# The closing stage of a Mamba and mixture-of-experts layer: factors one batch later, normalizing two and finishing three batches behind

**Trace summary.** The page is one execution under the profiler, slowest core; times in us unless marked ns, Lnnn a source line. Parts: engine busy times, 40 slices in busy tenths (PEclk is TensorE's granted clock), DMA queues, the critical chain, the costliest instruction groups (busy, mean ns, idle before and its releaser), DMA issues.

```text
span 1178.8 us, 22321 instructions
## 1 busy us (share of the span) xinstructions
PE 1047.4 (89%) x5681; PEld 798.5 (68%) x5698; DVE 642.7 (55%) x1829; ACT 552.7 (47%) x1196; POOL 771.5 (65%) x698
## 2 busy tenths in 40 slices
PE   4899999999999789994999999999998999999820
PEld 3788888887878677784667666667575667666620
DVE  2789999999999843211333344333333343343287
ACT  2888888878878634321232333233232233333132
POOL 4244446888888787775263877665565685776576
PEclk9999999999999898997999999999999999999875
DMA  9999999411112123333586999898797999997555
GB/s 330 414 414 414 415 412 326 163 68 68 69 62 74 68 90 118 129 129 136 148 178 167 204 217 228 186 218 192 163 207 159 203 215 211 196 213 151 98 185 195
DMA packets 136419, 230.86 MB, mean 196 GB/s; under 512 B 14880, under 2 KB 113312, under 8 KB 136224
## 3 DMA queue, kind: packets, MB, share of 16 engines
q1 hardware_dynamic: 94528, 168.88, 42.7%
q0 software_dynamic: 41824, 61.21, 26.3%
HBM read 91.58 MB, written 138.44 MB: 195 GB/s over the span
## 4 chain that ended last, share of the span: by engine, by line
PE 46%; issue 2%; DVE 2%; POOL 2%; ACT 1%; DMA 1%; DVEq 0%; ACTq 0%; POOLq 0%; SPq 0%
PE bank L680 28%; PE bank L972 8%; PE bank L977 6%; PE bank L683 5%; POOL x_rows L539 1%; POOL c_rs L666 1%; ACT cn L1281 0%; DVE c_st L1313 0%; DVE cacc L1594 0%; DVE fin L1603 0%; DMA xg<-x_rows 0%; DMA x_rows<-hx,slot_i 0%; DVE c_nm L1321 0%; DMA out<-fin 0%; DVE xgT L1536 0%
## 5 line engine op out<-in xcount | busy, mean ns | idle before, releaser
L623 POOL DMA_INDIRECT y_rows<-eo,rowid x220 | 341.0, 1550 | 205.2 <-issue 98.1
L680 PE MATMUL bank<-xgT,we_all 128*128 128x384 f32 (+1 forms) x1104 | 300.1, 427 | 4.0 <-DVE xgT L1536 2.6
L680 PEld LDWEIGHTS bank<-xgT,we_all 128*128 128x128 f32 x1104 | 177.6, 189 | 94.1 <-issue 8.1
L539 POOL DMA_INDIRECT x_rows<-hx,slot_i x192 | 199.9, 1041 | 58.6 <-issue 53.9
L680 PE MATMUL bank<-xT,win 128*128 128x256 f32 x640 | 151.4, 384 | 0.0
L1545 DVE TENSOR_TENSOR hid<-sg,bank 128x512 f32<-128x512 f32 x64 | 44.0, 688 | 176.1 <-PE bank L680 176.1
L680 PEld LDWEIGHTS bank<-xT,win 128*128 128x128 f32 x640 | 118.3, 193 | 14.3
L1337 DVE SCALAR_TENSOR_TENSOR acc<-bank,convp,acc 128x253 f32<-128x253 f32 (+2 forms) x288 | 116.1, 472 | 5.7 <-ACT acc L1108 5.6
L1256 ACT ACTIVATE eo<-bank,wrow 128x256 f32<-128x256 f32 x128 | 53.6, 470 | 135.8 <-PE bank L977 121.4
L972 PE MATMUL bank<-we_all,hid 128*128 128x256 f32 x440 | 106.7, 382 | 2.1 <-DVE eo L1566 2.1
L972 PEld LDWEIGHTS bank<-we_all,hid 128*128 128x128 f32 x440 | 84.1, 191 | 28.4 <-issue 2.5
(11 more groups left out here) (199 smaller groups left out, 1812.9 us busy)
## 6 DMA issues: line engine op xcount, KB each, us to landing
x_rows<-we_all SPq DMA_DIRECT2D x64, 963.0 KB, 24.7
xg<-x_rows SPq DMA_DIRECT2D x64, 481.5 KB, 3.9
we_all<-in_we SPq DMA_DIRECT2D x64, 368.0 KB, 4.3
y_rows<-we_all SPq DMA_DIRECT2D x2, 4864.0 KB, 46.2
we_all<-in_we SPq DMA_DIRECT2D x64, 128.0 KB
yb<-y_rows SPq DMA_DIRECT2D x32, 256.0 KB, 3.1
we<-in_we SPq DMA_DIRECT2D x128, 48.0 KB
xg<-x_rows SPq DMA_DIRECT2D x28, 160.5 KB, 4.1
```

The lines of the kernel that those rows point to most:

```text
L539: pool.indirect_dma_start(x_rows, bass.IndirectOffsetOnAxis(ap=slot_i[f % HRING][:, k:k + 1], axis=0), hx[f % HRING][:, k // TOPK, :], Non ...
L623: pool.indirect_dma_start(y_rows[par], bass.IndirectOffsetOnAxis(ap=idx[:, j:j + 1], axis=0), src[:, j, :], None, bounds_check=YROWS - 1, ...
L680: return nc.tensor.matmul(out, lhsT, rhs, start=first, stop=last)
```

**Timings so far.**

- time, median of 3: 1189.06 us (1188.03 to 1189.62)
- profiled execution, its own time: 1180.47 us
- its span: 1178.8 us
- first `total` of the closing stage: at 1117.5 us
- last `fin` begins: at 1173.45 us
- busy over the span: PE, DVE, ACT, POOL: 89%, 55%, 47%, 65%

**Reference program.**

```python
x = x + _layernorm(_L0_attn_ref(_layernorm(x), ...))      # Mamba-2
x = x + _layernorm(_L0_ffn_ref(_layernorm(x), ...))       # experts + shared expert

def _layernorm(x, eps=1e-05):
    m, v = mean(x), var(x)
    return (x - m) / sqrt(v + eps)
```

**Patch.** POOL makes the factors of batch `i - 1` (not `i`) before the total of batch `i + 2`, ACT normalizes batch `i - 2` (not `i - 1`) and VectorE finishes batch `i - 3` (not `i - 2`) in iteration `i`. SyncE's order is as it was.

```diff
@@ POOL
-            total(0)
-            total(1)
-            for b in range(NB):
+            def factors(b):
                 cols = bass.ts(b, TPB)
                 need(pool, "y_acc", b)
...
-                if b + 2 < NB:
-                    total(b + 2)
+
+            for i in range(-2, NB + 1):
+                if 0 <= i - 1 < NB:
+                    factors(i - 1)
+                if i + 2 < NB:
+                    total(i + 2)
@@ ACT
-                if 0 <= i - 1 < NB:
-                    normed(i - 1)
+                if 0 <= i - 2 < NB:
+                    normed(i - 2)
@@ VectorE
-            for i in range(NB + 2):
+            for i in range(NB + 3):
...
-                if 0 <= i - 2 < NB:
-                    finish(i - 2)
+                if 0 <= i - 3 < NB:
+                    finish(i - 3)
```

**After the run.** The edit cost 0.89% of the run time.

| | before | after |
|---|---|---|
| time, median of 22 runs each | 1187.38 us (1174.49 to 1191.26) | 1190.87 us (1188.69 to 1204.27) |
| after to before | | 1.0089, 95% interval 1.0063 to 1.0116 |
| span of the profiled execution | 1178.8 us | 1202.0 us |
| start of the first `total` | 1117.5 us | 1125.1 us |
| closing stage: first `total` to the end of the span | 61.3 us | 76.9 us |

By the interval the kernel became slower by 0.6 to 1.2%. The recorded ratio is not that of the two medians, which lie 3.5 us (0.3%) apart: the runs of either kernel fall in two groups some 13 us apart (1174 to 1177 and 1183 to 1191 us before, 1189 to 1194 and 1201 to 1204 us after), and a median depends on how many runs fall in each.

The account below looks back on a forecast made before the run. No engine was taken as full; late loads were to bound the closing stage. Batch pairs (11 to 14 us more), the first late load (1.5 us) and the last factors (0.7 us) made about 15 us more: 1204 us, range 1198 to 1209.

Parts of the forecast that it names:

- The loop: Closing stage: path from cacc through fin, load and total to the combine, closing over two batches, 8.2 to 8.9 us a pair.
- the five pairs: Closing stage, batches 6 to 15 taken two at a time: 11 to 14 us more in all.
- From the end of finish to the earliest combine: Closing stage: from fin's end through the issued loads and the total waiting for their data, 5.6 us.
- From cacc to the end of finish: Closing stage, VectorE: 3.34 us with c_ve held by POOL's total, or 2.6 us without.
- The sum for the stage: Closing stage: pairs, first late load and last factors together, about 15 us more.
- the first late load: Closing stage: an estimated 1.5 us more for the first load that comes late.
- the end after the last cacc, with its queued factors: End of the closing stage: last factors queue behind two earlier ones, an estimated 0.7 us more.
- making the factors a batch later: Closing stage: breaks the mutual wait of POOL's factors and VectorE's c_ve; alone saves a few tenths of a microsecond a batch.

**Why the prediction was right in its mechanism and wrong in its time.**

The main cause of the slowdown: SyncE issues the loads of batch b+5 behind the store of batch b, and the store waits for VectorE's finish of batch b (the addition of the residual), which the change puts one iteration later. The loads then come out one iteration late, and POOL's total, which adds the two loaded halves, waits for them (29.8 us in 14 waits, 6.9 in 3 before). VectorE's combine, which begins by writing `cacc`, waits for the total in turn, and the closing stage grows from 61.3 to 76.9 us. With the finish alone put back to two batches behind, the twelve batches from the cacc of batch 3 to that of batch 15 took 36.75 us as in the kernel before (36.67), against 52.10 in the changed one; with the loads alone put behind the store in the kernel before, they took 52.80.

Point by point:

- That the late finish holds the loads back and closes a loop over two batches: right. The loop was put at 8.2 to 8.9 us; the trace of the changed kernel has 8.79 us in a middle pair and 8.83 on average over the five pairs from the cacc of batch 5 to that of batch 15 (44.17 us), against 6.12 before (30.61 us).
- From the end of finish to the earliest combine, put at 5.6 us: 5.29 us (1159.09 to 1164.38). From cacc to the end of finish, put at 3.34 us with the variance step `c_ve` held back by POOL's total: 3.50 us (1155.59 to 1159.09), with `c_ve` at 1.03 us, ending 0.03 us after the total; without a total beside it, it takes 0.17 us. The Trainium skill, SBUF — State Buffer, section Terms, says that the port pair which VectorE and GpSimd (POOL) share is locked for a whole instruction and the loser fully blocks; the trace agrees as far as times go, with 1.03 us against 0.17, but no run here shows that the port pair is the reason.
- The sum for the stage, put at about 15 us: 15.6 us (76.9 - 61.3). Its terms: the five pairs 13.6 us more (put at 11 to 14), the first late load 1.9 us (the two batches ahead of the pairs; put at 1.5), the end after the last cacc, with its queued factors, 0.6 us (put at 0.7), and the first iterations 0.4 us less.
- The wait sits with the queue that issues, not with the transfer: the loads landed in 3.1 us (median) in both kernels, and left only 0.42 us after the store's issue (1159.11 to 1159.53). The Trainium skill, DMA: Bandwidth & Descriptors, section Anatomy of one DMA — SWDGE (gpsimd) path, says that DMA engines don't wait on semaphores and that any such wait happens on the issuing sequencer before dispatch. That section is on DMAs issued by GpSimd; the trace agrees for these, which SyncE issues, with loads that stood behind a waiting store and none that passed it.
- That making the factors a batch later would alone save a few tenths of a microsecond a batch: not borne out, and not settled. A batch whose data is there takes 2.84 us, 0.17 less than the 3.01 of the old order. But with the same lead of the loads as in the kernel before, the new order took 36.75 us (finish put back) and 37.57 us (loads moved ahead of the store) over the twelve batches, against 36.67: totals that come earlier wait for their data. No run had the new order with loads a further iteration ahead.
- The step that failed for the time: the sum added the 15 us to 1189.06 us, the median of three runs of the kernel before, as if the stages ahead of the closing one took equally long in the runs of both kernels, and the range of 1198 to 1209 us left them no room. Their end, the start of the first total, lies anywhere from 1112.3 to 1125.1 us in seven traces whose work is the same up to there. Of the kernel before's 22 runs 17 fell on the long side, as those three did, and its median of 1187.38 us is only 1.7 us under the base. Of the changed kernel's first 22 runs 15 fell on the short side, at 1188.69 to 1191.31 us, hence the median of 1190.87 and a measured loss of 0.89% (about 10.6 us) instead of 15. Compared by rank the shift is there: the five shortest runs of the two series average 1175.43 and 1189.25 us, the five longest 1189.61 and 1203.41, 13.8 us apart each time. A second series of the changed kernel, six runs, had its median at 1200.71 us, 1.41% over the kernel before, with no run on the short side.

No run of the changed kernel on the short side was traced. The nearest is a run of 1191.37 us of the kernel before with its loads put behind the store: its first total began at 1112.3 us and its closing stage took 77.4 us, so there a short time went with short early stages and a long closing stage. Why most of the first series fell on the short side and none of the second is open; the second shows only that it doesn't always come with the change.

**What to carry to other kernels.**

When a stage's store is moved later, look at what stands behind the store in the same queue: here one iteration of delay of the store took the loads' lead from two iterations to one, and a path of 5.3 us, from the end of finish through the load and the total to the combine, no longer fitted. Moving a finish later and moving the loads ahead of the store belong in one change (37.57 us over twelve batches instead of 52.10). Even that only undid the loss: the kernel before took 36.67 us, and its own loads moved ahead of the store gave 36.18. And where the stages ahead of the one in question vary from run to run, predict the stage from the trace and give the total the spread that the earlier stages have.

**What the runs showed of the hardware that was not expected.**

The work ahead of the closing stage, the same in all kernels, ended at times up to 12.8 us apart (first total at 1112.3 us in the kernel before with its loads behind the store, at 1125.1 us in the changed kernel). It builds up in the Mamba half, and there one multiplication on VectorE differs, by a factor of nearly three in some batches. The groups of instructions by line of the first 450 us, first the kernel before with its loads behind the store (busy us, mean ns of one, then the idle time ahead of them):

```profile
L1405 DVE TENSOR_TENSOR M<-M,Gm 128x1024 f32<-128x1024 f32 x16 | 27.8, 1740 | 4.8 <-ACT M L1079 4.8
```

The same view of the changed kernel:

```profile
L1407 DVE TENSOR_TENSOR M<-M,Gm 128x1024 f32<-128x1024 f32 x16 | 45.6, 2848 | 4.9 <-ACT M L1081 4.9
```

The difference is 17.8 us of VectorE's time, some of it hidden. In most batches it goes with who comes first. The timeline of the kernel before with its loads behind the store, one batch:

```profile
327.84 1.22 DVE L1405 TENSOR_TENSOR M<-M,Gm 128x1024 f32<-128x1024 f32 x1
328.50 2.79 POOL L595 TENSOR_TENSOR M<-M,Gm 128x1024 f32<-128x1024 f32 x1
```

The timeline of the changed kernel, the same batch:

```profile
335.20 2.38 POOL L595 TENSOR_TENSOR M<-M,Gm 128x1024 f32<-128x1024 f32 x1
335.25 3.42 DVE L1407 TENSOR_TENSOR M<-M,Gm 128x1024 f32<-128x1024 f32 x1
```

Where VectorE starts first, here 0.66 us ahead, it takes 1.22 us and POOL's own multiplication loses 0.41 us (2.79 for 2.38). Where POOL starts 0.05 us ahead, VectorE's takes 3.42 us and ends 1.09 us after POOL's. But the order of the recorded starts isn't all. In four of the traces one batch, the first of the long ones, has VectorE 0.5 to 0.7 us ahead and yet 4.0 to 4.1 us long, as here in the kernel before:

```profile
304.15 4.11 DVE L1405 TENSOR_TENSOR M<-M,Gm 128x1024 f32<-128x1024 f32 x1
304.79 2.38 POOL L595 TENSOR_TENSOR M<-M,Gm 128x1024 f32<-128x1024 f32 x1
```

What decides between the two is open. The length of the Mamba half goes with it: in the seven traces 0, 2, 4, 5, 5, 8 and 8 of the 16 batches have a multiplication of over 3 us, and that of the last batch starts at 399.3, 403.9, 406.1, 407.8, 409.6, 411.0 and 412.2 us, in this order. VectorE is near full there in the long case (97.63 us of 100 between 200 and 300 us in the changed kernel, 92.69 in the kernel before with its loads behind the store). The start of the first total follows, from 1112.3 us with none to 1125.1 us with eight, though not strictly. That this makes the groups of run times is the reading of these traces, each of a single run; no run forced one order or the other, so it wasn't shown by experiment.
